# Seeds and biases of an attention kernel awaited piece by piece, last values copied on chip, last seeds written by VectorE

## The chip, the cores and the metric

One core of a Trainium2 chip runs the kernel. The metric is the device time of one execution in microseconds (us), the median of several runs. Everything is fp32; products that need full precision are made of two fp32r parts, a high and a low one.

## What is computed

```python
x = x + tanh(g_xattn) * attention(layernorm(x), ctx, ctx, mask, relative_bias)    # 16 heads of 16
x = x + tanh(g_ffn) * ffn(layernorm(x))       # U1, V1, gelu, U2, V2: ranks of 64, width 1024
# attention, for batch b, head h:
scores = q @ k.T / sqrt(16) + relative_bias[h]      # 512 x 512; then -inf where the mask is false
out = softmax(scores, axis=-1) @ v                  # all heads side by side, then @ Wo.T + bo
```

There are 8 batches of 512 tokens by 256 numbers. The bias is one 512 x 512 table per head, the same for all batches.

## The kernel before

**Three stages.** First, for each of the 8 batches, tokens are normalised and turned, and queries, keys and values are projected. ScalarE makes the high part of each result and VectorE the low one; SP stores the parts of queries and keys (1 MB a time, L370) to a buffer in memory. Then comes attention, and last the output projection with the feed-forward part, batch by batch.

**Attention** goes through 32 steps (`STEPS`) of 8 units, 256 units in all (`UNITS`). A step is one head with half of the batches; a group of four steps does two heads: even, odd, even, odd (`head`, `half_of`, L274 to L278). A unit is a pair of batches with one tile of 128 tokens.

Every score is made twice. `scores` (TensorE, L1080) makes it with queries on partitions; VectorE adds the bias from `bias_q` and takes the maximum of each row (`bias_scores`, L866). GpSimd and VectorE turn the maxima into two more rows of the query stack, through memory. `turned_scores` (L1124) makes the score once more, keys on partitions, with the maxima subtracted in the product, on top of the bias that is already in the PSUM bank. That bias comes in two ways. For even units TensorE adds it (`add_bias`, L1112) from three bf16 parts that GpSimd splits (`split_bias`, `split_rest`). For odd units ScalarE copies it from `seed_t` into the bank, which is called a seed (`seed`, L719, recorded as L570). Then ScalarE takes the exponential (L717) and TensorE weighs the values (`weigh`, L1137). VectorE is 16 units ahead of the exponentials (`AHEAD`). It also reads, divides (with GpSimd) and turns the weighed values of each step (`read_values`, `invert_sums`, `turn_values`), and SP stores them to memory (`store_values`, L406).

**Order of the work.** TensorE's order is written out by hand. For each pair of units `w` (`PERIODS` = 128): one unit's scores, two turned scores, another unit's scores, the weighing of pair `w - 2`, the bias of the next even unit. Into the last three pairs the output projection of the first batch is put: one tile at `w` = 125, two at 126, one at 127. ScalarE's order is, per unit: exponential, after odd units the seed of the unit after next, then `load_ahead(e, r)`, the DMA issues that belong to unit `r` of step `e`. DMAs are issued on two queues, ScalarE's and SP's; an instruction behind a wait or an issue on such a queue stands until it is done.

**Buffers in memory space of the core.** `bias_q` holds two heads' biases in four pieces, `seed_t` two heads' seeds in two, `raw_even`/`raw_odd` what GpSimd splits, `turn` its parts. The query and key stacks (`q_st`, `k_st`) have four places. VectorE waits for all four pieces of a head's bias at once (L857), ScalarE for both pieces of its seeds (L722). In `load_ahead`, seeds are loaded in unit 4 of step 3 of a group (even head) and of step 0 of the next (odd head), biases in units 2 to 5 of steps 1 and 2.

**The stacks of steps 0 and 1** are loaded by SP in batches 5 and 6 of the first stage (L382 to L387), behind the stores of that batch. TensorE makes the first scores (unit 0) in batch 7, between the keys' and the queries' projection.

**Behind the exponentials** the values of each batch are read back from memory (`load_values`, L391) into `n_in`; the first two batches' in step 30 once the stores of steps up to 29 have landed. VectorE makes both parts of batch 0's (`first_values`, L941); for the others ScalarE makes the high (`split_values`, L753) and VectorE the low part. Then come the output projection, the residual (L973), normalisation, rank (`rank`, `narrow_rank`) and the gelus (L778).

## Time and profile before

| | us |
|---|---|
| median of 3 runs | 705.58 (705.15 to 707.27) |
| profiled execution, its own time | 705.6 |
| its span in the profile | 703.5 |
| TensorE matmuls busy | 612.1 (87%) |
| VectorE busy | 516.6 (73%) |
| ScalarE busy | 512.5 (73%) |
| GpSimd busy | 219.8 (31%) |
| mean granted TensorE clock | 0.951 |

The span goes from the first to the last instruction on record; the 2.1 us that the timed execution is longer lie around it. In the profile PE is TensorE, DVE VectorE, ACT ScalarE, POOL GpSimd and SP SyncE; ACTq and SPq are DMA issues on an engine's queue. "[1.58 <-DMA ...]" behind a row is the idle time of the engine ahead of this instruction and what ended it. A granted clock of 1.0 is 2.4 GHz, 0.5 is 1.2 GHz. "L570", "L791" and "L1026" are helpers' lines (a ScalarE copy, a VectorE subtraction, a matmul of parts).

### The profile page before, as it was taken

The page shows a single profiled execution, that of the slowest core. Times are in us where ns is not written, and L with a number is a line of the kernel's source. Part 1 is how long each engine was busy: PE and PEld are TensorE (multiplying, and loading weights), DVE is VectorE, ACT ScalarE, POOL GpSimd, SP SyncE. Part 2 cuts the span into 40 slices and gives each one's busy share as a digit, 9 for nine tenths or more (in the row PEclk, how much of TensorE's full clock was granted, in tenths as well). Part 3 has the DMA queues.
Part 4 walks back from the last instruction along what each step waited for, and adds up shares of the span by engine and source line. Part 5 has one row for each costly group of instructions (what it writes and reads, how often), then busy time and mean ns, then how long its engine had stood idle before and what let it go on. Part 6 is the DMA issues. An engine that isn't in the chain of part 4 may idle for free.

```text
span 703.5 us, 12585 instructions
## 1 busy us (share of the span) xinstructions
PE 612.1 (87%) x4188; PEld 293.3 (42%) x4188; DVE 516.6 (73%) x1454; ACT 512.5 (73%) x597; POOL 219.8 (31%) x292
## 2 busy tenths in 40 slices
PE   8869984899889888888899988988988778999997
PEld 7658861233323223233233333332332355666654
DVE  4736658789968889888889888888986364665552
ACT  4647741599869888888889988988989735555543
POOL 5541130053035026116115215215200323344440
PEclk9979995599979999999999999999999989999999
DMA  6668998567866687677677677776753321344201
GB/s 208 212 219 294 346 332 276 138 175 181 193 200 160 162 217 195 155 205 183 175 209 191 178 212 176 191 202 181 195 137 79 129 83 53 102 111 117 61 31 60
DMA packets 80499, 121.74 MB, mean 173 GB/s; under 512 B 21545, under 2 KB 35241, under 8 KB 80434
## 3 DMA queue, kind: packets, MB, share of 16 engines
q10 hardware_dynamic: 37696, 66.08, 35.2%
q1 hardware_dynamic: 42610, 54.82, 26.2%
q8 instruction: 33, 0.54, 0.3%
q14 instruction: 32, 0.26, 0.1%
q0 software_dynamic: 128, 0.03, 0.0%
HBM read 78.39 MB, written 29.88 MB: 154 GB/s over the span
## 4 chain that ended last, share of the span: by engine, by line
PE 34%; DMA 18%; ACT 16%; issue 13%; DVE 10%; ACTq 5%; POOL 2%; SPq 1%; DVEq 0%; POOLq 0%
ACT p_sb L717 10%; DMA seed_t<-in_bias_turned_dram 7%; PE ps L1026 7%; PE ps L1137 5%; PE ps L1080 5%; PE ps L1200 5%; PE ps L1194 4%; DMA bias_q<-xattn_relative_bias_dram 4%; ACTq L671 3%; ACT ps L570 3%; DMA c_in<-in_ctx_dram 3%; PE ps L1112 3%; DVE late L866 2%; PE ps L1235 2%; PE ps L1124 2%
## 5 line engine op out<-in xcount | busy, mean ns | idle before, releaser
L866 DVE CUSTOM_DVE_ANT_0 late<-ps,bias_q 128x512 f32<-128x512 f32 x512 | 329.8, 685 | 58.7 <-PE ps L1080 34.1
L717 ACT ACTIVATE p_sb<-ps 128x1024 f32<-128x1024 f32 x256 | 253.3, 1019 | 46.7 <-PE ps L1124 28.6
L1080 PE MATMUL ps<-k_st,q_st 49*128 49x512 f32 x512 | 131.9, 512 | 29.1 <-DVE mx L866 24.7
L570 ACT ACTIVATE ps<-seed_t 128x1024 f32<-128x1024 f32 x128 | 131.7, 1029 | 28.6 <-issue 15.0
L1124 PE MATMUL ps<-q_st,k_st 51*128 51x512 f32 x512 | 109.4, 448 | 34.5 <-ACT ps L570 32.7
L1137 PE MATMUL ps<-p_sb,v_all 128*17 128x512 f32 x1024 | 137.0, 609 | 0.0
L1080 PEld LDWEIGHTS ps<-k_st,q_st 49*128 49x128 f32 x512 | 50.1, 192 | 119.8 <-DVE mx L866 99.2
L1124 PEld LDWEIGHTS ps<-q_st,k_st 51*128 51x128 f32 x512 | 49.1, 190 | 83.6 <-ACT ps L570 78.6
L1112 PE MATMUL ps<-turn,ident 96*32 96x512 bf16 x1024 | 81.7, 391 | 0.0
L492 POOL TENSOR_TENSOR o_turned<-o_turned,o_recip 128x256 f32<-128x256 f32 x32 | 20.3, 633 | 179.5 <-DVE o_recip L905 179.5
L1112 PEld LDWEIGHTS ps<-turn,ident 96*32 96x32 bf16 x1024 | 29.8, 99 | 82.1 <-issue 53.3
L778 ACT ACTIVATE hT<-ps,b_col 128x512 f32<-128x512 f32 x64 | 39.6, 689 | 18.8 <-PE ps L1194 18.8
L486 POOL CAST m_parts<-mx 128x16 fp32r<-128x16 f32 x32 | 6.3, 196 | 123.1 <-DVE mx L866 123.1
L866 DVE DVE_READ_ACCUMULATOR2_ANT mx<- 128x1 f32 x512 | 42.5, 83 | 0.0
L455 POOL TENSOR_TENSOR rstd<-mv,eps_pow 128x4 f32<-128x4 f32 x16 | 6.0, 378 | 102.8 <-DVE mv L800 102.8
L1200 PE MATMUL ps<-hT,u_sb 128*64 128x512 f32 x128 | 35.2, 631 | 2.3 <-ACT hT L778 2.3
L1194 PE MATMUL ps<-pT,v_parts 128*128 128x512 f32 x128 | 37.1, 422 | 0.0
L1137 PEld LDWEIGHTS ps<-p_sb,v_all 128*17 128x17 f32 x1024 | 17.3, 96 | 35.6 <-issue 26.8
L1194 PEld LDWEIGHTS ps<-pT,v_parts 128*128 128x128 f32 x128 | 23.1, 192 | 18.0 <-issue 13.8
L570 ACT ACTIVATE pT<-ps 128x512 fp32r<-128x512 f32 x8 | 4.8, 597 | 29.5 <-PE ps L1026 29.5
L901 DVE STREAM_TRANSPOSE o_turned<-ps 128x512 f32<-128x512 f32 x32 | 22.8, 711 | 4.4 <-PE ps L1137 4.4
L602 ACT ACTIVATE x_in<-x_in,shift,rstd 128x256 f32<-128x256 f32 x32 | 16.6, 589 | 11.6 <-DVE shift L806 11.6
(114 smaller groups left out, 863.3 us busy)
## 6 DMA issues: line engine op xcount, KB each, us to landing
bias_q<-xattn_relative_bias_dram ACTq DMA_DIRECT2D x60, 256.0 KB, 4.9
qk_parts_dram<-even_parts SPq DMA_DIRECT2D x8, 1024.0 KB, 6.3
seed_t<-in_bias_turned_dram ACTq DMA_DIRECT2D x32, 256.0 KB, 4.8
values_dram<-o_sb SPq DMA_DIRECT2D x32, 256.0 KB, 3.7
q_st<-qk_parts_dram SPq DMA_DIRECT2D x62, 128.0 KB, 4.0
k_st<-qk_parts_dram ACTq DMA_DIRECT2D x60, 128.0 KB, 3.0
turn<-late ACTq DMA_DIRECT2D x32, 192.0 KB, 3.9
turn<-parts_even ACTq DMA_DIRECT2D x28, 192.0 KB, 4.1
```

The costliest lines, as they stand in the source:

```text
L570: return nc.scalar.activation(dst, src, ACT.Identity)
L717: nc.scalar.activation(p_sb[:, n % RING], ps[:, bank:bank + 2, :], ACT.Exp).then_inc(exp_done, 1)
L778: nc.scalar.activation(hT[:, f, :], ps[:, FF_BANKS[f % len(FF_BANKS)], :], ACT.Gelu_apprx_tanh, bias=b1_col[:, f:f + 1]).then_inc(gelu_don ...
L866: nc.vector.tensor_tensor_reduce(out=t_sb[:, s, :], in0=ps[:, score_bank(j), :], in1=bias_q[:, h % 2, qt, :], scale=1.0, scalar=LOWEST, op ...
L901: nc.vector.transpose(o_turned[:, :, :].rearrange("p k c -> p (k c)"), ps[:, O_BANK, :]).then_inc(o_read, 1)
L1026: ins = nc.tensor.matmul(dst, a, b, start=(n == 0), stop=(n == len(terms) - 1))
L1080: nc.tensor.matmul(ps[:, score_bank(2 * i + s), :], q_st[at:at + ROWS_S, u, pair, qt * P:(qt + 1) * P], k_st[at:at + ROWS_S, u, pair, :], ...
L1112: nc.tensor.matmul(ps[VW * c:VW * (c + 1), T_BANK + s, :], ident_3[:, :], turn[:, h % 2, c, kt * S:(kt + 1) * S], start=True, stop=False)
L1124: ins = nc.tensor.matmul(ps[:, T_BANK + 2 * (n % 2) + s, :], k_st[at:at + ROWS_T, u, pair, kt * P:(kt + 1) * P], q_st[at:at + ROWS_T, u, p ...
L1137: ins = nc.tensor.matmul(ps[VW * g:VW * g + VC, O_BANK, :], v_all[:, h, TT * b + kt, :], p_sb[:, ORDER.index((kt, pair)), s, :], start=(k ...
L1194: ins = nc.tensor.matmul(ps[:, FF_BANKS[f % len(FF_BANKS)], :], v1[:, f * P:(f + 1) * P], pT[:, :], start=(n == 0), stop=(n == 1))
L1200: ins = nc.tensor.matmul(ps[RANK * k:RANK * (k + 1), 7, :], u2_sb[:, f + k, :], hT[:, f + k, :], start=(f == 0), stop=(f == FJ - 2))
```

## The change

What it does, by place:

- `bias_in` and `seed_in` become one semaphore per piece. VectorE waits for a piece of the bias when it comes to it, ScalarE for a piece of the seeds. A load waits for the last reader of its own piece only.
- `load_ahead`: seeds go out in units 5 and 7 of steps 2 (even head) and 3 (odd head) of the group before; biases in units 1 to 4 of steps 1 and 2; the raw halves of both heads in units 4 to 7 of step 0.
- The bias of head 1 is loaded in batch 2 of the first stage; before, behind the last batch.
- The stacks of steps 0 and 1 go out on ScalarE's queue, in batches 5 and 6, in two halves each.
- The first two batches' values are loaded in step 28 up to head 13; those of heads 14 and 15 are copied from `o_sb` into `n_in`, ahead of the store. ScalarE makes batch 0's high part behind unit 248, VectorE the low one.
- The seeds of units 243, 245 ... 255 are written by VectorE, between its other work.
- Batch 2's values and tokens are loaded ahead of the store of step 31. ScalarE runs a small gelu behind the last exponential. Batch 0's output projection is two tiles at `w` = 125 and two at 126, and `turn_normalised(0)` waits for 255 exponentials instead of 256.

```diff
+LATE_SEED = UNITS - AHEAD + 3
...
@@ sync
                     for t in range(i - 2, i):
-                        sp.dma_start(bias_q[:, 0, t], bias_v[0][:, t]).then_inc(bias_in[0], 16)
+                        sp.dma_start(bias_q[:, 0, t], bias_v[0][:, t]).then_inc(bias_in[0][t], 16)
...
-                if i in (5, 6):
-                    for z in range(2):
-                        for u in range(2):
-                            sp.wait_ge(parts_stored[z][u], 16 * 2)
-                    for s in range(2):
-                        load_stack(i - 5, s)
...
+            def load_first_values(u):
+                half, g = place(POST[u])
+                sp.dma_start(n_in[:, u, 0, :], values_v[half, g, 0, :, 0:DH]).then_inc(n_loaded[u], 16)
+                sp.dma_start(n_in[0:LAST_ROWS, u, 1, :], values_v[half, g, 1, 0:LAST_ROWS // DH, 0:DH]).then_inc(n_loaded[u], 16)
+
+            def copy_first_values(e):
+                sp.wait_ge(o_ready, e + 1)
+                at = LAST_ROWS + DH * (e % 2)
+                for u in range(2):
+                    g = place(POST[u])[1]
+                    sp.dma_start(n_in[at:at + DH, u, 1, :], o_sb[VW * g:VW * g + DH, e % 2, :]).then_inc(n_loaded[u], 16)
...
+                if e in (STEPS - 3, STEPS - 2):
+                    copy_first_values(e - 1)
                 if e >= 1:
                     store_values(e - 1)
-                if e == STEPS - 2:
+                if e == STEPS - 4:
                     for u in range(2):
-                        sp.wait_ge(o_stored[u], STORED * (STEPS // 2 - 1))
-                    for i in range(2):
-                        load_values(i)
+                        sp.wait_ge(o_stored[u], STORED * 13)
+                    sp.wait_ge(turn_in[0], TURN_LOADS * (H // 2))
+                    for u in range(2):
+                        load_first_values(u)
+            for u in range(2):
+                sp.wait_ge(o_stored[u], STORED * (STEPS // 2 - 1))
+            load_values(2)
+            load_tokens(2)
             store_values(STEPS - 1)
...
@@ scalar
+                if i in (5, 6):
+                    for z in range(2):
+                        for u in range(2):
+                            act.wait_ge(parts_stored[z][u], 16 * 2)
+                    load_stack(i - 5, 0)
                 if i + 1 < B:
                     ctx_parts(i + 1)
+                if i == 2:
+                    act.wait_ge(w_low, 4)
+                    for t in range(PIECES):
+                        act.dma_start(bias_q[:, 1, t], bias_v[1][:, t]).then_inc(bias_in[1][t], 16)
...
                 copy_values(i)
+                if i in (5, 6):
+                    load_stack(i - 5, 1)
                 high_part(1, i)
...
             def load_bias(h, t):
-                act.wait_ge(biased, 16 * (last_step(h - 2) + 1))
+                act.wait_ge(biased, 16 * last_step(h - 2) + 4 * (t + 1))
...
             def load_seed(h, t):
                 if h >= 2:
-                    act.wait_ge(seeded, 4 * (last_step(h - 2) + 1))
+                    act.wait_ge(seeded, 4 * last_step(h - 2) + 2 * (t + 1))
...
-                if e % 4 in (0, 3) and 1 < h < H:
-                    if r < 4:
-                        load_turn(h, r)
-                    if r == 4:
-                        for t in range(SPLIT):
-                            load_seed(h, t)
+                if e % 4 in (0, 3) and 1 < h < H and r < 4:
+                    load_turn(h, r)
                 if even < H:
-                    if e % 4 == 0 and r in (5, 6):
-                        load_raw(even, r - 5)
-                    if e % 4 == 1 and r < SPLIT:
-                        load_raw(odd, r)
-                    if e % 4 == 1 and 2 <= r < 2 + PIECES:
-                        load_bias(even, r - 2)
-                    if e % 4 == 2 and 2 <= r < 2 + PIECES:
-                        load_bias(odd, r - 2)
+                    if e % 4 == 0 and r >= 4:
+                        load_raw((even, odd)[r // 6], r % 2)
+                    if e % 4 == 1 and 1 <= r < 1 + PIECES:
+                        load_bias(even, r - 1)
+                    if e % 4 == 2 and 1 <= r < 1 + PIECES:
+                        load_bias(odd, r - 1)
+                    if e % 4 in (2, 3) and r in (5, 7):
+                        load_seed((even, odd)[e % 2], r // 7)
...
-                if n % 8 == 1 and half_of(n // 8) == 0:
-                    act.wait_ge(seed_in[h % 2], 16 * SPLIT * (h // 2 + 1))
+                if n % 4 == 1 and half_of(n // 8) == 0:
+                    act.wait_ge(seed_in[h % 2][kt - SPLIT], 16 * (h // 2 + 1))
...
-                if n % 2 and n + 2 < UNITS:
+                if n % 2 and n + 2 < LATE_SEED:
                     seed(n + 2)
                 load_ahead(n // 8, n % 8)
+                if n == UNITS - 8:
+                    first_values()
+            nc.scalar.activation(unused[:, :], gates[:, :], ACT.Gelu_apprx_tanh)
...
@@ vector
-                if i % 8 == 0 and half_of(e) == 0:
-                    dve.wait_ge(bias_in[h % 2], 16 * PIECES * (h // 2 + 1))
+                if half_of(e) == 0 and pair == 0:
+                    dve.wait_ge(bias_in[h % 2][qt], 16 * (h // 2 + 1))
...
+            def seed(n):
+                h, kt = head(n // 8), ORDER[n % 8][0]
+                dve.wait_ge(seed_in[h % 2][kt - SPLIT], 16 * (h // 2 + 1))
+                dve.wait_ge(exp_done, n - 1)
+                src = seed_t[:, h % 2, kt - SPLIT:kt - SPLIT + 1, :].broadcast_to([P, 2, S])
+                nc.vector.tensor_copy(ps[:, T_BANK + 2:T_BANK + 4, :], src).then_inc(seeded_late, 1)
...
+            turn_m(STEPS - 1)
+            seed(LATE_SEED)
+            gate_rows()
+            seed(LATE_SEED + 2)
+            read_values(STEPS - 3)
+            invert_sums(STEPS - 3)
+            seed(LATE_SEED + 4)
+            turn_values(STEPS - 3)
+            ffn_high_parts()
+            seed(LATE_SEED + 6)
+            ffn_low_parts()
+            seed(LATE_SEED + 8)
+            split_values(0)
+            seed(LATE_SEED + 10)
             read_values(STEPS - 2)
             invert_sums(STEPS - 2)
+            seed(LATE_SEED + 12)
             turn_values(STEPS - 2)
             residual(0)
...
@@ tensor
-                if w == PERIODS - 1:
-                    project_out(0, 3, 1)
...
                 if w == PERIODS - 3:
                     pe.wait_ge(biased, 2 * UNITS)
-                    project_out(0, 0, 1)
+                    project_out(0, 0, 2)
                 if w == PERIODS - 2:
-                    project_out(0, 1, 2)
+                    project_out(0, 2, 2)
...
-            pe.wait_ge(exp_done, UNITS)
+            pe.wait_ge(exp_done, UNITS - 1)
             turn_normalised(0)
```

## Rows read from the trace of the kernel before

**Rows 1.** The page: busy us of each engine, share of the span, instructions.
```profile
PE 612.1 (87%) x4188; PEld 293.3 (42%) x4188; DVE 516.6 (73%) x1454; ACT 512.5 (73%) x597; POOL 219.8 (31%) x292
```

**Rows 2.** Waits: who waited for whom, us in total, times, longest.
```profile
ACT ps L570 <- DMA seed_t<-in_bias_turned_dram: 9.2, 9, 2.4
ACT p_sb L717 <- issue: 9.1, 28, 0.8
...
DVE late L866 <- DMA bias_q<-xattn_relative_bias_dram: 7.6, 6, 1.8
```

**Rows 3.** ScalarE in order of time, attention: start, us, engine, line, operation.
```profile
143.51 1.01 ACT L717 ACTIVATE p_sb<-ps 128x1024 f32<-128x1024 f32 x1
...
197.07 1.03 ACT L570 ACTIVATE ps<-seed_t 128x1024 f32<-128x1024 f32 x1 [2.36 <-DMA seed_t<-in_bias_turned_dram]
...
364.81 1.92 ACT L717 ACTIVATE p_sb<-ps 128x1024 f32<-128x1024 f32 x2
...
416.52 1.03 ACT L570 ACTIVATE ps<-seed_t 128x1024 f32<-128x1024 f32 x1 [0.91 <-DMA seed_t<-in_bias_turned_dram]
417.48 1.92 ACT L717 ACTIVATE p_sb<-ps 128x1024 f32<-128x1024 f32 x2
...
536.96 1.92 ACT L717 ACTIVATE p_sb<-ps 128x1024 f32<-128x1024 f32 x2
```

**Rows 4.** One stretch: length, busy PE, PEld, DVE, ACT, POOL, clock, DMA share, GB/s.
```profile
200.00:205.00 5.00, 5.00 (x28) 1.61 (x24) 2.74 (x10) 2.78 (x4) 1.47 (x2) 0.50 0.58 164
```

**Rows 5.** ScalarE in order of time, the tail.
```profile
551.32 1.03 ACT L570 ACTIVATE ps<-seed_t 128x1024 f32<-128x1024 f32 x1
...
554.23 1.03 ACT L570 ACTIVATE ps<-seed_t 128x1024 f32<-128x1024 f32 x1
558.72 1.94 ACT L717 ACTIVATE p_sb<-ps 128x1024 f32<-128x1024 f32 x2 [3.46 <-PE ps L1124]
...
579.49 1.34 ACT L758 ACTIVATE n_h<-n_in,bv_col 128x512 fp32r<-128x512 f32 x2 [1.65 <-DMA n_in<-values_dram]
580.84 1.28 ACT L778 ACT_TABLE_LOAD   x1
582.14 3.00 ACT L778 ACTIVATE hT<-ps,b_col 128x512 f32<-128x512 f32 x5
```

**Rows 6.** VectorE in order of time, one row of the first stage, then the tail.
```profile
93.90 1.23 DVE L791 TENSOR_TENSOR xT_l<-ps,xT_h 128x1024 fp32r<-128x1024 f32 x1 [1.68 <-ACT xT_h L570]
...
544.55 0.69 DVE L962 CAST v_parts<-ranks_raw 128x1024 fp32r<-128x1024 f32 x1
...
554.82 0.88 DVE L944 TENSOR_SCALAR n_h<-n_in,bv_col 128x512 fp32r<-128x512 f32 x2 [7.99 <-DMA n_in<-values_dram]
...
563.64 1.28 DVE L973 SCALAR_TENSOR_TENSOR late<-ps,gates,x 128x1024 f32<-128x1024 f32 x1 [4.14 <-PE ps L1026]
```

**Rows 7.** All engines in order of time, batches 5 to 7 of the first stage.
```profile
76.08 1.06 ACT L570 ACTIVATE cT_h<-c_in 128x1024 fp32r<-128x1024 f32 x1 [1.58 <-DMA c_in<-in_ctx_dram]
...
88.64 0.47 PE L1026 MATMUL ps<-xT_h,wT_h 128*128 128x512 f32 x1
...
89.29 1.98 SPq L325 DMA_DIRECT2D q_st<-qk_parts_dram  x2
...
91.26 0.39 PE L1026 MATMUL ps<-xT_h,wT_l 128*128 128x512 f32 x1
...
100.23 0.49 PE L1080 MATMUL ps<-k_st,q_st 49*128 49x512 f32 x2 [2.09 <-DMA k_st<-qk_parts_dram]
...
103.40 0.88 SPq L329 DMA_DIRECT2D k_st<-qk_parts_dram  x2
...
105.88 0.69 ACT L612 ACTIVATE v_parts<-ps,qk_b 128x512 fp32r<-128x512 f32 x1 [6.43 <-PE ps L1026]
```

**Rows 8.** Key stack loads on ScalarE's queue: issue min/median/max ns, landing us.
```profile
L675 ACTq DMA_DIRECT2D k_st<-qk_parts_dram x120: 308/332/1822, 117.8 to 516.3; - x120
...
DMA to landing us min/median/max: 2.0/3.0/6.0
```

More of the change, by code:

```diff
@@ L39 @@
 VALUE_LOADS = 16 * 2
+FIRST_LOADS = 16 * 4
+LAST_ROWS = 6 * DH
 M_LOADS = 16 * 2
@@ L204, in flamingo_kernel @@
         stack_in = [sem(f"stack_in{u}") for u in range(STACKS)]
-        bias_in = [sem(f"bias_in{u}") for u in range(2)]
+        bias_in = [[sem(f"bias_in{u}_{t}") for t in range(TT)] for u in range(2)]
         raw_in = [sem(f"raw_in{u}") for u in range(2)]
-        seed_in = [sem(f"seed_in{u}") for u in range(2)]
+        seed_in = [[sem(f"seed_in{u}_{t}") for t in range(SPLIT)] for u in range(2)]
         seeded = sem("seeded")
+        seeded_late = sem("seeded_late")
         part_done = sem("part_done")
@@ L228, in flamingo_kernel @@
         x3_loaded = [sem(f"x3_loaded{u}") for u in range(2)]
-        n_first = sem("n_first")
         n_high = sem("n_high")
@@ L621, in copy_values, with load_key_stack, load_query_stack, load_stack @@
                 ins.then_inc(v_copied, 1)
+            def load_key_stack(e, n):
+                dst, src = key_rows(e, n // 2)[n % 2]
+                act.dma_start(dst.rearrange("r t s -> r (t s)").bitcast(F32), src).then_inc(stack_in[slot(e)], 16)
+            def load_query_stack(e, n):
+                dst, src = query_rows(e, n // 2)[n % 2]
+                act.dma_start(dst.rearrange("r t s -> r (t s)").bitcast(F32), src).then_inc(stack_in[slot(e)], 16)
+            def load_stack(e, s):
+                for n in (2 * s, 2 * s + 1):
+                    load_query_stack(e, n)
+                    load_key_stack(e, n)
             weight_high(0, 2)
@@ L726, in seed, with first_values @@
                 copy(ps[:, T_BANK + 2:T_BANK + 4, :], src).then_inc(seeded, 1)
-            act.wait_ge(w_low, 4)
-            for t in range(PIECES):
-                act.dma_start(bias_q[:, 1, t], bias_v[1][:, t]).then_inc(bias_in[1], 16)
+            def first_values():
+                act.wait_ge(n_loaded[0], FIRST_LOADS)
+                for j in range(J):
+                    ins = nc.scalar.activation(n_h[:, j, :], n_in[:, 0, j, :], ACT.Identity, bias=bv_col[:, j:j + 1])
+                ins.then_inc(n_high, 1)
             act.wait_ge(qk_low[1], B)
@@ L738, in _ @@
                 act.wait_ge(parts_stored[0][u], 16 * (B // 2))
-            for n in range(4):
-                load_query_stack(2, n)
-                load_key_stack(2, n)
+            for s in range(2):
+                load_stack(2, s)
             seed(1)
@@ L910, in turn_values @@
                     dve.wait_ge(o_stored[e % 2], STORED * (e // 2))
+                if e >= STEPS - 2:
+                    for u in range(2):
+                        dve.wait_ge(n_loaded[u], FIRST_LOADS)
                 nc.vector.transpose(o_sb[:, e % 2, :], o_turned[:, :, :].rearrange("p k c -> p (k c)")).then_inc(o_ready, 1)
@@ L926, in _ @@
                     nc.vector.memset(ps[:, O_BANK, :], 0.0).then_inc(bank_cleared, 1)
-            for w in range(PERIODS - 4):
+            for w in range(PERIODS - 8):
                 for i in (2 * w + AHEAD, 2 * w + AHEAD + 1):
-                    if i < UNITS:
-                        bias_scores(i)
-                if w % 4 == 0 and 2 * w + AHEAD <= UNITS:
+                    bias_scores(i)
+                if w % 4 == 0:
                     turn_m((2 * w + AHEAD) // 8 - 1)
@@ L1119, in turned_scores @@
                     pe.wait_ge(m_in[e % 2], M_LOADS * (e // 2 + 1))
-                if n % 2:
+                if n % 2 and n < LATE_SEED:
                     pe.wait_ge(seeded, n // 2 + 1)
+                if n % 2 and n >= LATE_SEED:
+                    pe.wait_ge(seeded_late, (n - LATE_SEED) // 2 + 1)
                 for s in range(2):
```

46 lines of the change are left out of this document (11 added, 35 removed).

## The prediction, as it was made before the change was run

> **What bounds the kernel now.** I read the page's busy times first [rows 1]. TensorE is at 87%, VectorE and ScalarE at 73% each, and the slices show that the two are near 90% between 125 and 545 us, so over the long middle stage no engine has much to spare. Which of them limits it has to be read from the waits, the second view [rows 2]: ScalarE waited 9.2 us for seeds and VectorE 7.6 us for biases. The third view, ScalarE's order of time [rows 3], gives the pace. A step is 8 units; the exponential of unit 8 starts at 143.51 and that of unit 240 at 536.96, so 29 steps took 393.45 us, 13.57 each. The longest stretch without a wait for biases is the four steps from 364.81 to 417.48; they took 52.67 us, with one seed wait of 0.91 in them. Without it they are 51.76 us, 12.94 a step. So the stage loses 0.63 us a step to late transfers and what follows from them. What follows can be seen behind the worst seed wait, 2.36 us at 197.07: in the stretch from 200 to 205 us the granted clock was 0.50, that is 1.2 of the 2.4 GHz [rows 4], after TensorE had stood waiting for the seed. A bias wait of up to 1.8 us [rows 2] holds VectorE, and through the score banks TensorE.
>
> Then the tail. VectorE stands 7.99 us before the first values' high parts at 554.82, for values that went out to memory and came back [rows 6]. TensorE has the first output projection in its order and waits for them, so ScalarE stands 3.46 us before 558.72 [rows 5]. Batch 0's residual starts at 563.64 [rows 6]. Later ScalarE waits 1.65 us for batch 2's values at 579.49, then loads the gelu table for 1.28 us, and the first gelu starts at 582.14 [rows 5].
>
> Last, the change from projection to attention. TensorE waits 2.09 us for the first stack at 100.23, and the high part of the last queries comes only at 105.88, after 6.43 us of idle time of ScalarE [rows 7].
>
> **The sum, part by part**, against the profiled execution: 703.5 us of span and 705.6 us as timed, beside a median of 705.58, so nothing needs to be shifted.
>
> Seeds and biases in the stage. Each load is waited for by its own piece and goes out sooner: seeds in units 5 and 7 of steps 2 and 3 of a group of four, where before they went in unit 4 of step 3 and of the next step 0 and were needed after unit 7. That is ten units or more of lead in place of three; at 13.0 / 8 = 1.6 us a unit, 16 us against 5. The seed waits go. Biases go out one unit sooner and are read in four pieces two units apart, so the last piece has six more units; those waits go too. What is late next is nothing in memory: the step is then the 12.94 us that the three engines need when they pass work to each other. I take 13.0, a little above, because the clean stretch holds only one turn of the heads: 29 x (13.57 - 13.0) = 16.5 us. Bounds: 18.2 us at 12.94, and 8.4 us if only half of the 16.8 us of waits [rows 2] comes back. The loads of the raw halves move by up to two units, from ScalarE's queue to the same queue, and cost nothing while they run beside an activation of 1.02 us; one issue is 0.33 us in the median [rows 8]. The ones that bunch up now (a key load, a turn load and then two seed loads) become fewer.
>
> Tail, first values. Fourteen heads' rows are loaded early from memory, and the last two are copied from the chip's own buffer, on SP's queue ahead of the store. A load's landing is 2.0 to 6.0 us, median 3.0 [rows 8]. ScalarE now makes their high part after unit 248: two activations, 1.34 us as at 579.49 [rows 5], in front of an exponential, which costs 1.3. The copy goes out behind the transposition that follows the seed of unit 247 and lands some 4.6 us after exponential 245, when exponential 248 is due 4.4 us after it, so a few tenths more at most. The stall of 3.46 us is gone.
>
> VectorE's seven seeds. ScalarE's pair of units is 2.91 us now, from seed to seed at 551.32 and 554.23 [rows 5]: two exponentials and a seed. After the change the ring is one exponential (1.02), VectorE's seed, the transposed scores (0.5) and three handovers of about 0.05. No row has VectorE copying into PSUM. The nearest on both sides: 0.69 us for a cast of 1024 numbers within SBUF, 1.23 for a subtraction of 1024 numbers with PSUM on one side [rows 6]. With 1.23 the ring is 2.9 us and the seven seeds bring nothing; with 0.69 it is 2.4, and six pairs bring 3 us. I take 1.23, for that PSUM side. What else stands in VectorE's queue between two seeds (the weights' low parts, a subtraction of the same size) is shorter than the rest of the ring.
> The Trainium skill (VectorE: DVE Perf Modes, the perf-mode tier table) gives 2x for a copy of fp32 within SBUF and at most 1x for fp32 with any PSUM operand. By that rule the price is 1.23 and the gain nil; no run here has shown it for a write.
>
> Together: the stall's 3.5 and 0.7 of the last projected tile, which no longer stands between the last exponentials, less 1.3 and 0.2: batch 0's residual starts 2.7 us sooner. Bounds: 5.7 with fast seeds, and 0 if the copy takes 6.0 us.
>
> Tail, second part. Batch 2's values are loaded before the last store, and the gelu table behind the last exponential, where ScalarE has nothing to do. The table's 1.3 us go whole. Of the wait of 1.65 us I take 0.9, since ScalarE must then wait for batch 1's projection. 2.2 us; bounds 1.3 and 2.9.
> The Trainium skill (ScalarE: Activation LUTs, What ACT_TABLE_LOAD costs) puts a switch of tables at about 2.7 us with the drain; by it the part would bring 1.4 us more. The trace has the gelu 1.30 us behind the load's start, and that is what I count.
>
> Start of attention. Sixteen stack loads leave SP for ScalarE's queue in batches 5 and 6. Gain: twelve query matmuls took 3.0 us in batch 6, 88.64 to 91.65. TensorE was ready for batch 7's from 98.14 on (100.23 less 2.09) [rows 7]; with two pairs of scores (0.5 each) it needs 4.0 us, so 102.2 in place of 105.88 for the high part: 3.7 us, the stall and the slow clock behind it. Loss: on SP the sixteen took 6.5 + 7.0 us, 0.84 each, 89.29 to 104.28 with the stores of batch 6 between them [rows 7]; 0.33 each is the other end. They stand in front of the context's high part, which starts at 76.08 with 1.58 us of idle before it, and TensorE has hardly a gap in this stage. At 0.5 each, with half of the time beside running activations, and one short wait for the store of batch 3: 3 us. Net gain 0.7; bounds 3.7 and a loss of 9.8 (13.5 - 3.7). The 1 MB of bias moved to batch 2 lies where ScalarE idles and costs nothing there.
>
> Sum: 16.5 + 2.7 + 2.2 + 0.7 = 22.1 us; 705.6 - 22.1 = 683.5 us.
>
> **Rivals.** (a) The stage keeps half of its loss: key and bias loads share the same units in steps 1 and 2, and queue time takes the place of the waits, as where ScalarE now waits behind issues, 9.1 us in 28 places [rows 2]. Only 8.4 comes back: 691.6 us. For it: the clean stretch is only four steps. Against: those four steps held such pairs already. Chance 0.2. (b) The change doesn't do what it says in the stage: the true limit is TensorE and VectorE handing three score banks to each other, and a seed in time finds ScalarE waiting for TensorE. Then only tail and start count, 5.6 us: 700.0 us. Against it: the steps from 364.81 on [rows 3], which ran faster as soon as the waits were small. Chance 0.07. (c) The copies and VectorE's queue: the copy needs 6.0 us, ScalarE holds exponential 249 for three more and the first tail term falls away: 686.2 us. Chance 0.1. (d) The other side: ScalarE's queue in batches 5 and 6. The longest issue of a stack part was 1.82 us [rows 8]. If all sixteen cost that and none is hidden, the start loses 29.1 - 3.7 = 25.4 us while the rest brings 21.4: 709.6 us. It decides from a mean of 1.57 us an issue on. Chance 0.03.
>
> **Chances.** Forecast 0.6. About 0.3% (2.1 us) is what a measurement here tells from no change. Slower by more: (d), 0.03. Within it: 0.03, the part of (b) in which the start of attention loses some of the 5.6 us. Faster by more: the rest, 0.94. The range for 8 in 10 runs from 676 (18.2 + 5.7 + 2.9 + 3.7 gives 675.1) to 694, which takes in (a) and (c) with two more lost at the start, and leaves (b) and (d) out.
>
> **What would show it.** In the profile after: no seed or bias DMA among the long waits; unit 8 to unit 240 in 377 us; no granted clock of 0.50 between 150 and 560 us; VectorE's seeds at 1.2 us; no idle of 3 us before the last exponentials; the table load straight behind them; the first gelu 20 us sooner. The forecast is wrong if the 29 steps take over 385 us, if ScalarE waits over 1 us for the copied values, or if the first exponential comes later than at 129.0.

## The result and the profile after

The changed kernel takes **688.1 us** (median of 4 runs, 685.8 to 690.9), the kernel before beside it 705.4 us: a ratio of 0.976, with a 95% interval from 0.973 to 0.980. Forecast were 683.5 us and a range from 676 to 694. The profiled execution took 688.3 us, with a span of 686.5; all of the split below is of such executions.

| stretch of the span, us | before | after | saved | forecast |
|---|---|---|---|---|
| start to first exponential | 129.00 | 129.27 | -0.3 | 0.7 |
| to unit 8 | 14.51 | 14.19 | 0.3 | - |
| unit 8 to unit 240, 29 steps | 393.45 | 382.16 | 11.3 | 16.5 |
| unit 240 to batch 0's residual | 26.68 | 25.04 | 1.6 | 2.7 |
| residual to first gelu | 18.50 | 15.97 | 2.5 | 2.2 |
| first gelu to end | 121.4 | 119.9 | 1.5 | - |
| sum | 703.5 | 686.5 | 17.0 | 22.1 |

The page of the kernel after, first its busy times:

```profile
PE 610.1 (89%) x4188; PEld 293.4 (43%) x4188; DVE 527.2 (77%) x1459; ACT 507.9 (74%) x593; POOL 219.8 (32%) x292
```

Against [rows 1] VectorE has 10.6 us more: the seven seeds (7 x 1.23 is 8.6) and a cast that took longer (below). The waits of the kernel after:

```profile
DVE late L894 <- POOL m_parts L499: 19.9, 29, 0.8
...
DVE late L894 <- PE ps L1120: 14.0, 28, 2.3
...
DVE late L894 <- issue: 10.4, 18, 1.4
...
ACT p_sb L740 <- issue: 5.5, 16, 0.9
```

Both DMA waits of [rows 2] are gone: no row of this view has a seed or a bias piece as what was waited for in the stage. A row is new: VectorE's idle time before its bias additions that nothing outside ended, 10.4 us in 18 places, where it was 0.5 in one. ScalarE in order of time, with the exponentials of units 8 and 240, and between them the worst stall that is left:

```profile
143.46 1.02 ACT L740 ACTIVATE p_sb<-ps 128x1024 f32<-128x1024 f32 x1
...
226.13 1.02 ACT L740 ACTIVATE p_sb<-ps 128x1024 f32<-128x1024 f32 x1
226.15 1.51 ACTq L636 DMA_DIRECT2D k_st<-qk_parts_dram  x1
227.70 0.60 ACTq L706 DMA_DIRECT2D turn<-parts_even  x1
228.41 1.02 ACT L740 ACTIVATE p_sb<-ps 128x1024 f32<-128x1024 f32 x1 [1.25 <-PE ps L1179]
...
525.62 1.01 ACT L740 ACTIVATE p_sb<-ps 128x1024 f32<-128x1024 f32 x1
```

The second key load's issue took 1.51 us, half a microsecond more than the exponential beside it, and the turn load's stood behind it. The next exponential starts 0.1 us after the second issue ends (228.30), whatever releaser is named. Then TensorE stood 1.52 us for the seed, and the clock fell once:

```profile
232.00:236.00 4.00, 3.81 (x28) 1.36 (x21) 2.62 (x10) 2.53 (x4) 0.00 (x0) 0.64 0.64 156
```

That is the only drop left between 150 and 550 us, at 0.50 from 231.49 to 234.90; before there were three stretches in a row below 0.75, the middle one at 0.50 [rows 4]. The tail, VectorE in order of time:

```profile
533.54 1.23 DVE L956 COPY ps<-seed_t 128x1024 f32<-128x1024 f32 x1 [0.82 <-ACT p_sb L740]
534.68 0.70 DVE L942 STREAM_TRANSPOSE o_sb<-o_turned 128x512 f32<-128x512 f32 x1
535.30 0.62 DVE L985 CAST u_h<-ranks_raw 128x256 fp32r<-128x256 f32 x1
535.84 2.86 DVE L986 CAST v_parts<-ranks_raw 128x1024 fp32r<-128x1024 f32 x1
538.62 1.22 DVE L956 COPY ps<-seed_t 128x1024 f32<-128x1024 f32 x1
...
550.65 1.24 DVE L999 SCALAR_TENSOR_TENSOR late<-ps,gates,x 128x1024 f32<-128x1024 f32 x1
```

GpSimd in the same stretch:

```profile
533.40 4.74 POOL L545 TENSOR_TENSOR x<-x,row_b 128x1024 f32<-128x1024 f32 x2
```

And TensorE, with its longest idle time between the last heads:

```profile
539.89 0.50 PE L1166 MATMUL ps<-q_st,k_st 51*128 51x512 f32 x2 [2.72 <-DVE ps L956]
```

VectorE's seed is 1.23 us, as priced. The cast of 1024 numbers that had taken 0.69 us [rows 6] takes 2.86, beside GpSimd's two additions; the seed queued behind it is late, and TensorE stands 2.72 us. ScalarE at the tail's end:

```profile
550.63 1.94 ACT L740 ACTIVATE p_sb<-ps 128x1024 f32<-128x1024 f32 x2 [1.84 <-PE ps L1166]
552.59 1.28 ACT L779 ACT_TABLE_LOAD   x1
...
566.62 3.77 ACT L806 ACTIVATE hT<-ps,b_col 128x512 f32<-128x512 f32 x6
```

The table load has left the space before the first gelu, which comes 15.5 us sooner than in [rows 5]. Behind the first gelu, TensorE before the change:

```profile
583.46 1.98 PE L1200 MATMUL ps<-hT,u_sb 128*64 128x512 f32 x4 [2.27 <-ACT hT L778]
```

And after:

```profile
567.92 1.08 PE L1240 MATMUL ps<-hT,u_sb 128*64 128x512 f32 x4
```

Before, TensorE had stood 2.27 us for that gelu, and the granted clock was at 0.50 from 583.13 to 586.54 us. After, it did not stand, and the clock was at 1.00 from there to the last microseconds. The third such group of products ends 7.6 us behind the start of the gelu before, and 6.2 after. This is where the 1.5 us behind the first gelu come from.

And the start, ScalarE again:

```profile
74.98 0.67 ACTq L640 DMA_DIRECT2D q_st<-qk_parts_dram  x1
75.69 1.50 ACTq L636 DMA_DIRECT2D k_st<-qk_parts_dram  x1
...
78.24 1.06 ACT L581 ACTIVATE cT_h<-c_in 128x1024 fp32r<-128x1024 f32 x1 [3.81 <-issue]
...
88.98 1.06 ACT L581 ACTIVATE cT_h<-c_in 128x1024 fp32r<-128x1024 f32 x1 [3.52 <-DMA c_in<-in_ctx_dram]
...
105.95 1.26 ACT L623 ACTIVATE v_parts<-ps,qk_b 128x512 fp32r<-128x512 f32 x2 [2.77 <-PE ps L1066]
...
129.27 1.02 ACT L740 ACTIVATE p_sb<-ps 128x1024 f32<-128x1024 f32 x1 [9.88 <-PE ps L1166]
```

Stack parts are issued in front of the context's high part, which starts 2.2 us later than in [rows 7], the next one 3.4 us later (88.98 against 85.62). What TensorE wins by having its stacks is spent there: the queries' high part comes at 105.95, against 105.88.

### The profile page after: what moved, and what is told of

Same layout as the page of the kernel before. It is cut to its first block, busy times and chain, and to the rows that moved or that the text cites. A ratio compares the mean times of both kernels' runs of the same rounds, so it can differ in the third digit from the quotient of the medians.

```text
span 686.5 us, 12617 instructions
## 1 busy us (share of the span) xinstructions
PE 610.1 (89%) x4188; PEld 293.4 (43%) x4188; DVE 527.2 (77%) x1459; ACT 507.9 (74%) x593; POOL 219.8 (32%) x292
## 4 chain that ended last, share of the span: by engine, by line
PE 37%; issue 16%; DVE 11%; ACT 10%; ACTq 3%; DMA 2%; POOL 2%; SPq 1%; DVEq 0%; POOLq 0%
PE ps L1179 8%; ACT p_sb L740 7%; PE ps L1120 6%; PE ps L1066 5%; PE ps L1240 5%; PE ps L1234 4%; DVE late L894 4%; PE ps L1152 4%; PE ps L1166 3%; ACT ps L581 3%; ACTq L706 3%; PE ps L1275 2%; DMA q_st<-m_rows_dram 2%; DVE mx L894 2%; DVE o_turned L929 1%
## 5 line engine op out<-in xcount | busy, mean ns | idle before, releaser
L581 ACT ACTIVATE ps<-seed_t 128x1024 f32<-128x1024 f32 x121 | 124.5, 1029 | 16.8 <-issue 11.2
L1166 PE MATMUL ps<-q_st,k_st 51*128 51x512 f32 x512 | 107.1, 447 | 21.2 <-ACT ps L581 13.7
L806 ACT ACTIVATE hT<-ps,b_col 128x512 f32<-128x512 f32 x64 | 39.6, 688 | 17.3 <-PE ps L1234 17.2
L1066 PE MATMUL ps<-xT_h,wT_h 128*128 128x512 f32 x32 | 15.5, 485 | 11.9 <-DVE v_parts L865 8.9
```

What stands on the lines that cost most here:

```text
L581: return nc.scalar.activation(dst, src, ACT.Identity)
L806: nc.scalar.activation(hT[:, f, :], ps[:, FF_BANKS[f % len(FF_BANKS)], :], ACT.Gelu_apprx_tanh, bias=b1_col[:, f:f + 1]).then_inc(gelu_don ...
L1066: ins = nc.tensor.matmul(dst, a, b, start=(n == 0), stop=(n == len(terms) - 1))
L1166: ins = nc.tensor.matmul(ps[:, T_BANK + 2 * (n % 2) + s, :], k_st[at:at + ROWS_T, u, pair, kt * P:(kt + 1) * P], q_st[at:at + ROWS_T, u, p ...
```

## The experiments

Each edits the changed kernel; e9_all joins three of the edits, and e10_after_again makes none. Ratios are to the kernel before on the same chip, where the change itself has 0.976 in its first comparison and 0.981 (0.977 to 0.985) when run again. "29 steps" is unit 8 to unit 240 in the profiled execution.

### The stage: seeds

**e1_seeds_back**: both seed loads of a head again in unit 4 of steps 3 and 0.

```diff
+                    if r == 4:
+                        for t in range(SPLIT):
+                            load_seed(h, t)
...
-                    if e % 4 in (2, 3) and r in (5, 7):
-                        load_seed((even, odd)[e % 2], r // 7)
```

> The changed kernel with its seed loads back in their old places (unit 4 of steps 3 and 0 of a group), all else as changed. Theory A (the seed waits were the larger part of the stage's loss): ScalarE waits for seeds again some 8 to 9 us in all, at the same places, and the stretch from unit 8 to unit 240 grows from 382.2 us to about 391; the time is about 697 us. Rival B (the bias waits were the larger part, or the stage is paced by VectorE so that a seed in time finds ScalarE waiting anyway): the stretch stays within 3 us of 382 and the time is 688 to 691 us.

Measured: 697.7 us, ratio 0.993 (0.989 to 0.996); 29 steps in 389.97 us, 7.8 more than with the change. But ScalarE waited only 0.5 us for seeds in all, where it had been 9.2 [rows 2]. ScalarE in order of time:

```profile
459.01 1.03 ACT L742 ACTIVATE p_sb<-ps 128x1024 f32<-128x1024 f32 x1
459.03 1.58 ACTq L698 DMA_DIRECT2D seed_t<-in_bias_turned_dram  x2
460.65 0.57 ACTq L702 DMA_DIRECT2D raw_even<-in_bias_turned_dram  x1
461.32 1.03 ACT L742 ACTIVATE p_sb<-ps 128x1024 f32<-128x1024 f32 x1 [1.29 <-PE ps L1181]
```

Three issues take the queue from 459.03 to 461.22, and the exponential starts 0.1 us after them. TensorE then stood 1.4 us, and in the next stretch the clock was low:

```profile
464.00:468.00 4.00, 4.00 (x24) 1.20 (x22) 1.57 (x5) 2.40 (x4) 1.81 (x5) 0.57 0.80 258
```

So placing the seeds is the larger part of the gain, and what the old place costs here is issue time on ScalarE's queue more than late data: the 28 seed issues of the stage sum to 17.2 us in this run, 18.1 before, 9.7 with the change. ScalarE's idle time before exponentials put down to "issue" or to the weighing (L1181, as in the row above) is 14.2 us in this run against 6.8 with the change, which is about what the stage grew by. The raw half that issues behind the seeds is one that the change moved to unit 4; in the kernel before it stood in unit 5. So this is not the old stage exactly, and how much of the 9.2 us of waits would be left without that is open.

### The stage: biases

**e2_bias_one_wait**: VectorE waits once for a head's four bias pieces; they are loaded as in the change. **e5_one_wait_early**: the same, and the loads a unit sooner. The lines on `load_bias` below are of e5 alone, the wait is of both.

```diff
-                    if e % 4 == 1 and 1 <= r < 1 + PIECES:
-                        load_bias(even, r - 1)
+                    if e % 4 == 1 and r < PIECES:
+                        load_bias(even, r)
...
-                if half_of(e) == 0 and pair == 0:
-                    dve.wait_ge(bias_in[h % 2][qt], 16 * (h // 2 + 1))
+                if i % 8 == 0 and half_of(e) == 0:
+                    dve.wait_ge(bias_in[h % 2], 16 * PIECES * (h // 2 + 1))
```

> The changed kernel, but VectorE waits for the four pieces of a head's bias at once, on one semaphore, with the loads as early as in the change. Theory A (VectorE paces the stage and each further wait in its order costs it 0.1 us, so that the piecewise waits themselves cost 0.22 us in each of 14 steps): VectorE's steps of the first half of a head fall from 13.23 us to 13.0, and what the wait for the last piece costs comes on top; if the last piece has landed, the stretch from unit 8 to 240 is about 379 us and the time 685 us; if not, VectorE shows waits for the bias DMA of up to 1.5 us and the gain is lost. Rival B (the waits are free, the 13.23 comes from elsewhere): these steps stay at 13.23 us and the stretch is 382 us or more.

> The changed kernel with one wait for a head's bias, as in the run before, and the four loads one unit sooner still (units 0 to 3 of steps 1 and 2). Theory A (each further wait costs VectorE 0.1 us, and what the one wait gave was lost because the last piece landed late): the bias waits fall under 1 us in all, VectorE's steps are 13.0 us for the first half of a head and 12.9 for the second, the stretch from unit 8 to 240 is 379 us or less, and the time is 685 us. Rival B (the loads move into the units in which key loads are issued and push those out): ScalarE waits behind issues more, the stretch stays at 381 to 383 us.

e2: 688.0 us, ratio 0.977 (0.970 to 0.983); 29 steps in 381.31 us. e5: 686.2 us, ratio 0.978 (0.972 to 0.984); 29 steps in 378.16 us, the shortest of all runs. Both times lie within the noise of the change's own. In e2 five waits for bias pieces were back, 5.1 us in all; in e5 no such wait is left, nor the new row:

```profile
DVE late L894 <- PE ps L1120: 21.3, 47, 2.3
...
DVE late L894 <- issue: 0.5, 1, 0.5
```

What the waits for pieces cost is seen between two bias additions in VectorE's order of time, at the same place of the same step. The changed kernel:

```profile
370.54 0.69 DVE L894 CUSTOM_DVE_ANT_0 late<-ps,bias_q 128x512 f32<-128x512 f32 x1
...
371.87 0.69 DVE L894 CUSTOM_DVE_ANT_0 late<-ps,bias_q 128x512 f32<-128x512 f32 x1 [0.51 <-issue]
```

And e5:

```profile
367.36 0.68 DVE L894 CUSTOM_DVE_ANT_0 late<-ps,bias_q 128x512 f32<-128x512 f32 x1
...
368.59 0.69 DVE L894 CUSTOM_DVE_ANT_0 late<-ps,bias_q 128x512 f32<-128x512 f32 x1 [0.42 <-PE ps L1120]
```

1.33 us against 1.23. The two places of a step where this is seen (the second and the fourth piece) make up 0.20 us; at the third piece the time is 1.53 us in both. Between the first additions of one step and the next it is 13.22 to 13.24 us in all seven steps 0 of a group of four, against 12.98 to 13.07 in e5 and 13.00 to 13.02 in the kernel before. The split holds over all profiles: at these two places of all steps 0 in the stage it is 1.32 to 1.34 us in the eight with a wait for each piece, and 1.23 to 1.24 in the five with one wait (before, e2, e5, e9, e11). In steps 1 of a group other delays lie on top; the shortest is 13.11 us with the change and 12.89 in e5. VectorE's order of work is the ring that sets the step when nothing is late, and a wait in it counts even where the data have long been there.

**e11_bias_back**: one wait, and the loads as before the change, a unit later than in e2.

> The changed kernel with the biases loaded and awaited as in the kernel before (one wait for a head's four pieces, the pieces issued in units 2 to 5), the seeds as changed. Theory (the seeds are the larger part of the stage's gain; of the biases only the earlier load gains anything, since a wait for each piece costs what it saves): the 29 steps in 381 to 384 us, with a VectorE wait for bias pieces of 5 us or more in all, and a time of 686 to 690 us. Rival (biases awaited in pieces are a good part of the gain by themselves): 29 steps in 387 us or more and a time of 693 us or more.

Measured: 689.4 us, ratio 0.980 (0.975 to 0.985); 29 steps in 379.34 us, with 3.1 us of waits for biases where I had expected 5 or more. The rival, that the waits in pieces are a good part of the gain, falls: the stage is no longer than with them, and shorter than I had written. Over all profiles of the new seeds, the stage took 379.8 to 382.2 us in the seven with a wait for each piece and 378.2 to 381.3 in the four with one wait. The sum says 3.1 us (VectorE has 14 first-half steps in this stretch, by 0.22), the means of these profiles (381.2 and 379.6) say 1.5; the size is not settled better than that. Set side by side, the stage is 393.5 us with both old, 390.0 with the new biases alone (e1), 379.3 with the new seeds alone (e11) and 382.2 with both: the new seeds carry the gain, and beside them the new biases bring nothing.

### The start of attention

**e3_stacks_on_sp**: the stacks of steps 0 and 1 on SP's queue, ahead of batches 5 and 6 as in the kernel before. **e8_stacks_sp_early**: the same, one batch sooner.

The edit of e8 (e3 has `(5, 6)` and `i - 5`; in both, ScalarE's loads of the stacks are left out):

```diff
+                if i in (4, 5):
+                    for z in range(2):
+                        for u in range(2):
+                            sp.wait_ge(parts_stored[z][u], 16 * 2)
+                    for s in range(2):
+                        load_stack(i - 4, s)
...
```

> The changed kernel with the stacks of steps 0 and 1 loaded by SP again, in batches 5 and 6 behind the stores, all else as changed. Theory A (moving them gave a stack in time but took the same from the batches before: 0 net): the first exponential comes between 128.5 and 129.5 us as in both kernels (129.0 and 129.3), TensorE waits some 2 us for the first stack at 100 us, ScalarE no longer stands 3.8 us behind issues at 78 us, and the time stays at 688 us. Rival B (the move cost more than it gave): the first exponential comes at 126 to 127.5 us and the time is 686 us or less. Rival C (the move gained and another term was dearer): the first exponential comes after 131 us.

> The changed kernel with the stacks of steps 0 and 1 on SP's queue, but one batch sooner than before the change (batches 4 and 5), so early as on ScalarE's queue without holding ScalarE. Theory A (the stall for the first stack, 2.1 us, and the slow clock behind it are worth 3 to 4 us if ScalarE isn't held): TensorE doesn't wait for a stack, the queries' high part of batch 7 comes at 102 to 103 us and the first exponential at 126 us; the time is 685 us. Rival B (the loads push the context of batch 7 back on the shared memory path whatever queue issues them): the wait for the context stays at 3 us or more, the first exponential comes at 128.5 to 129.5 us, the time is 688 us.

e3: 689.2 us, ratio 0.980 (0.972 to 0.987), first exponential at 128.82: TensorE again waits 2.1 us for its first stack, and the queries' high part is at 105.50. Moving the stacks to ScalarE's queue brings nothing, gain and loss are about equal. e8: 686.0 us, ratio 0.978 (0.974 to 0.983), and both halves are seen apart:

```profile
85.48 1.06 ACT L595 ACTIVATE cT_h<-c_in 128x1024 fp32r<-128x1024 f32 x1 [1.20 <-DMA c_in<-in_ctx_dram]
...
101.88 1.26 ACT L637 ACTIVATE v_parts<-ps,qk_b 128x512 fp32r<-128x512 f32 x2 [2.77 <-PE ps L1073]
...
125.20 1.02 ACT L747 ACTIVATE p_sb<-ps 128x1024 f32<-128x1024 f32 x1 [6.01 <-PE ps L1173]
```

The context's high part is back at its old place and the queries' comes 4.1 us sooner, as does the first exponential. The run's own time fell by less, since this execution lost 2 us in the tail, for the reason below.

### The tail

**e4_casts_later**: VectorE's two casts for the next stage's weights go one seed later, the subtractions that follow from them ahead of the last seed.

```diff
+            seed(LATE_SEED + 6)
             ffn_high_parts()
-            seed(LATE_SEED + 6)
-            ffn_low_parts()
             seed(LATE_SEED + 8)
             split_values(0)
...
             invert_sums(STEPS - 2)
+            ffn_low_parts()
             seed(LATE_SEED + 12)
```

> The changed kernel with VectorE's two casts of the feed-forward weights one seed later and the subtractions behind them three seeds later, so that they no longer run beside GpSimd's additions to the tokens. Theory A (the cast of 1024 numbers took 2.86 us in place of 0.69 because GpSimd was at work on the memory both use; TensorE then stood 2.7 us for a seed): the cast takes 0.69 us again, the idle time of TensorE before that seed's scores falls under 1 us, the tail gets about 2.0 us shorter and the time is about 686 us. Rival B (the cast was slow for another reason, such as ScalarE's or the DMAs' traffic): it takes over 2 us in its new place too and the time stays at 688 us.

Measured: 686.2 us, ratio 0.974 (0.967 to 0.980); unit 240 to the residual in 23.94 us, 1.1 less than the change, where I had expected 2.0. GpSimd in order of time:

```profile
530.00 4.70 POOL L545 TENSOR_TENSOR x<-x,row_b 128x1024 f32<-128x1024 f32 x2
```

VectorE in the same stretch:

```profile
534.34 0.51 DVE L985 CAST u_h<-ranks_raw 128x256 fp32r<-128x256 f32 x1
534.77 0.68 DVE L986 CAST v_parts<-ranks_raw 128x1024 fp32r<-128x1024 f32 x1
```

The long cast now starts 0.07 us behind the second addition's end and takes 0.68 us. TensorE's longest idle time between the last heads is 1.54 us, where I had expected less than 1.

**e6_scalar_seeds**: ScalarE writes all seeds, as before the change (`LATE_SEED = UNITS + 1`, VectorE's seven calls left out).

> The changed kernel with all seeds written by ScalarE as before; VectorE writes none. Theory A (VectorE's copy of 1024 numbers takes 1.23 us, so the ring of exponential, seed and scores is as long as ScalarE's two exponentials and a seed; only the seed held back by the slow cast costs): unit 240 to the residual takes 24 to 25 us against 25.0, the time is 687 to 688 us. Rival B (VectorE's seeds bring something, since ScalarE is free for the first values' high part): unit 240 to the residual takes 26 us or more and the time is 690 us.

Measured: 686.8 us, ratio 0.980 (0.975 to 0.984); 25.68 us to the residual, 0.6 more than the first profile of the change and between the two ranges expected. Here the cast ran ahead of GpSimd's additions (532.43, against 534.39) and took 0.69 us, so this run lacks the late cast as well as VectorE's seeds. The fair partner is e4, which has VectorE's seeds and a cast of 0.68 us. ScalarE in e6:

```profile
524.62 1.92 ACT L740 ACTIVATE p_sb<-ps 128x1024 f32<-128x1024 f32 x2
...
541.22 1.92 ACT L740 ACTIVATE p_sb<-ps 128x1024 f32<-128x1024 f32 x2
```

And in e4:

```profile
522.24 1.01 ACT L740 ACTIVATE p_sb<-ps 128x1024 f32<-128x1024 f32 x1
...
538.92 1.02 ACT L740 ACTIVATE p_sb<-ps 128x1024 f32<-128x1024 f32 x1 [1.01 <-PE ps L1166]
```

From unit 240 to unit 251 (in e6 the second exponential of the last row, at 542.13) it is 17.51 us in e6 and 16.68 in e4; to the residual it is 25.68 against 23.94. In e6 the clock was at 0.50 from 542.07 to 545.48, so the second difference holds that too. VectorE's seeds bring between 0.8 and 1.7 us where nothing holds them up, and the late cast takes it back in the change.

**e7_table_late**: without the small gelu behind the last exponential.

> The changed kernel without the small gelu behind the last exponential, so that the gelu table is loaded where it was, ahead of the first real gelu. Theory A (1.3 us of table load come back, whole): from batch 0's residual to the first gelu 17.2 us against 16.0, and what follows grows too if TensorE's clock falls in the gap (119.9 us from the first gelu to the end now, 121.4 before the change); the time is 689.5 to 691 us. Rival B (the load is hidden there too, as the values of batch 2 no longer come late): 16.0 us and 688 us.

Measured: 689.8 us, ratio 0.984 (0.979 to 0.989); residual to first gelu 17.76 us, 1.8 more than the change. Not all of that is the table's. ScalarE in e7:

```profile
563.61 0.60 ACT L581 ACTIVATE pT<-ps 128x512 fp32r<-128x512 f32 x1 [4.82 <-PE ps L1065]
...
566.45 1.28 ACT L805 ACT_TABLE_LOAD   x1
```

The load starts 16.47 us after the residual (549.98), and the gelu 1.29 us behind it: that is the table's part. The rest, 0.5 us, lies ahead of the load, where the high part of the rank already comes 13.63 us after the residual, against 13.23 with the change. This stretch varies without any edit to it: 15.8 to 16.9 us in the eleven profiles with the early table. From the first gelu to the end it is 120.0, as with the change: the 1.5 us saved there do not come from the table, but from the clock, as said above.

### Together, and once more

**e9_all** has the edits of e5, e8 and e4 at once (the casts that its expectation names are those of e4, of the next stage's weights); **e10_after_again** is the changed kernel, on the same chip.

> Four edits to the changed kernel together: the stacks of batches 0 and 1 back on SP's queue but ahead of batches 4 and 5; VectorE waits once for a head's four bias pieces, which are loaded in units 0 to 3 of the steps before; the casts of the copied values after the last seeds. Theory (the parts add): first exponential at about 125.2 us of the span (129.27 in the changed kernel), the 29 steps in about 378 (382.2), from unit 240 to the first residual about 24 (25.0), with TensorE's granted clock at 1.00 from 530 to 545; in all a span of about 677 and a time of 677 to 680 us, 1.2 to 1.6% under the changed kernel beside it. Rival (the parts don't add, since the earlier start only makes the last heads' shares late and the gate lowers the clock before the last heads, as in the runs with 27 us there): a time of 683 to 686 us, within 0.5% of the changed kernel.

> The changed kernel once more, word for word, as the other side of the run with the four edits, and for what varies from run to run in it. Both theories: 685 to 690 us, 29 steps in 381 to 383, first exponential at 128.7 to 129.5. Theory on the tail: between the seeds of the last heads TensorE stands idle for about 2.7 us once, and where the granted clock falls behind that idle (rows under 0.8 between 535 and 545) unit 240 to the first residual takes 27 us, else 25.

| | time, us | ratio to before | first exponential | 29 steps | unit 240 to residual |
|---|---|---|---|---|---|
| e9_all | 679.5 (679.0 to 683.1, 6 runs) | 0.967 (0.964 to 0.971) | 124.38 | 379.74 | 23.96 |
| e10_after_again | 689.4 (686.1 to 692.4, 6 runs) | 0.981 (0.977 to 0.985) | 130.36 | 382.07 | 26.92 |

The parts add: 10.0 us less than the change, 1.4%, and no run of the one within the range of the other. Singly, none of e4, e5 and e8 is clear of the change by its interval; together they are. The stage gave 1.7 us less than the 4 expected, the start 0.8 more. e9_all beats both kernels. The profiled execution of e10 is the slowest of its six (692.4 us), so the stretches of the two differ by more than their medians do; its first exponential, at 130.36, is later than the 129.5 at most that I had expected.

e10 also shows what made the tail 25 us in one profile and 27 in another of the same code. Stretches of e10:

```profile
535.00:540.00 5.00, 3.06 (x30) 0.93 (x22) 5.00 (x5) 3.50 (x5) 4.35 (x2) 1.00 0.38 128
540.00:545.00 5.00, 3.91 (x20) 1.28 (x22) 4.44 (x6) 1.71 (x3) 0.00 (x0) 0.53 0.02 3
```

TensorE stood 2.69 us up to 541.09, and the clock was at the lower level from 540.33 to 547.16: 26.92 us in place of 25.04. It fell for as long in e2, e5, e8 and e11, with 2.85, 2.75, 2.72 and 3.01 us of idle time (27.0 to 27.7 us to the residual), for half as long (3.4 us) in e1 and e7 with 3.00 and 2.73 (26.0 and 25.8), and not at all in the first profile of the change with 2.72 and in e3 with 2.96 (25.0 and 25.3). It also held in the kernel before, with 2.99, and fell for 3.4 us in e6, whose longest idle time is 1.78. In e4 and e9, where that is 1.54 and 1.55 us, it stayed up between the last heads, and the stretch is 23.94 and 23.96. So moving the casts saves 1 us where the clock had held, 2 where it had fallen for the shorter time and 3 or more for the longer.

## Why the prediction was right, and where it was off

The sum of 22.1 us came out at 17.0; the time lies in the range, and sign and main cause held. The terms that the sum names came to 15.1 us; the 0.3 up to unit 8 and the 1.5 behind the first gelu were forecast by none, and are luck as far as the forecast goes. By its own steps:

- **Seeds and biases in the stage, 16.5 forecast, 11.3 measured: the term that was mis-sized.** That both waits would go is so, and of the low clocks one is left. The step that failed is "What is late next is nothing in memory: the step is then the 12.94 us". The change puts waits for pieces into VectorE's order, and I priced them at nothing. They add 0.22 us to 14 first-half steps, 3.1 us by that sum, 1.5 by the means of the profiles. What remains over my 377.0 is by the sum about what the one step with the 1.51 us issue lost (15.13 us against 13.0): the rival of queue time was right in kind at that place. The sign that I had named, no granted clock of 0.50 between 150 and 560 us, was missed too: it was there from 231.49 to 234.90, and again from 555.75 on. The clean pace itself was right: 13.0 us a step of VectorE's first additions in e5, and e5's stage of 378.2 is 1.2 off the forecast.
- That the loads "cost nothing while they run beside an activation" and that the bunched ones would become fewer is how the seeds' part worked. I had put the old loss down to transfers that came late; in e1 the stage is 7.8 us longer with hardly a wait for seeds, and the issues, two seeds and in part a raw half in a row, are what the trace shows in its place.
- **Start, 0.7 forecast, -0.3 measured.** The gain of 3.7 us is there to be had (in e8 the queries' high part comes 4.0 us sooner than before the change). The loss was 3 in the sum; it was 3.4 at the context's high part and 4.1 at the queries', against e8: the sixteen issues from 74.98 to 91.13 took 9.8 us, 0.61 each where I had 0.5, and the context's load, issued behind them, came late too. By my own test, a first exponential after 129.0, this step is wrong, by 1 us; whether in sign too is less sure, as the other profiles with the same start have the first exponential between 128.67 and 130.75.
- **First values, 2.7 forecast, 1.6 measured.** The stall of 3.46 us is gone, and no wait for the copied values was seen. VectorE's seed cost 1.23 us, as priced by the PSUM side. That it brings nothing is so of the change only because of the late cast: without it the seeds bring 0.8 to 1.7 us (e4 against e6). Missed was what I called shorter than the rest of the ring, VectorE's other work between two seeds: a cast of 0.69 us in [rows 6] that took 2.86 here.
  The Trainium skill (SBUF — State Buffer, Who interferes with whom) says that a cast in a two-port mode and a GpSimd instruction hold one pair of ports against each other for a whole instruction. The trace agrees: in the change GpSimd's second addition ends at 538.14 us and the cast at 538.70, and in all nine profiles with the long cast the two ends lie 0.55 to 0.56 us apart.
- **Second part, 2.2 forecast, 2.5 measured.** e7 gives the table 1.3 of it, as priced; the other 1.2, for 0.9 in the sum, are batch 2's values and what the clock did. The 1.5 us after the first gelu were in no term. The first gelu comes 15.5 us sooner, not 20.
- The rivals: (a) half back in the stage would have left it at 385.0 us; it is 382.2, nearer to that than to my 377.0, though ScalarE's waits behind issues fell, from 9.1 to 5.5 us; (b), (c) and (d) did not come, the last because a mean issue was 0.61 us and not 1.57.

## What to carry to other kernels

When a change takes waits for memory away, ask which engine's own order sets the pace then, and price what the change adds to that order: an extra wait there can cost in every round, even if it is always met; give it up by loading sooner (e5). Look at the longest run of DMA issues between two instructions of a computing engine, not at their mean: in e1 two or three in a row held ScalarE back, and the clock with it. Moving such a run to an idle queue pays only if that queue reaches it in time (e8 against e3).

## What the hardware showed that I had not expected

- A semaphore wait that is already met costs VectorE about 0.10 us between two additions (1.33 us for 1.23), at two places of each of the seven steps 0, in all eight profiles with such waits; at a third place it costs nothing (1.53 us with and without).
- A VectorE cast of 1024 fp32 numbers within SBUF took 2.84 to 2.86 us in the nine profiles where it met GpSimd's addition, and 0.68 to 0.69 in the four where it ran ahead of it or behind it (before, e4, e6, e9). GpSimd's two additions kept their 2.4 us each, and VectorE's copy into PSUM (1.23) and its transpositions (0.70) kept theirs beside them.
- The issue of one load on ScalarE's queue (a key load 0.33 us in the median, others up to 0.7) took 1.0 to 1.8 us in a few places of the stage in each profile. In the change it was at 193.20, 226.15, 332.67, 384.45 and 454.52 us, three times beside a run of 2.0 to 3.3 us of issues on SP's queue, at 454.52 beside one of 1.3, and at 193.20 beside a single one of 0.34. The cause is open.
- With an idle time of TensorE of 2.69 to 3.01 us between the last heads, the granted clock fell in seven profiles and held in three (2.72, 2.96 and 2.99 us). It fell in one with 1.78 us at most, and held in two with 1.54 and 1.55.
